# A decoder layer on one core: split loads at the first stages, one store of the normalised rows, another order of SyncE's loads and stores, VectorE in attention's last sums

**Trace summary.** The page is one execution under the profiler, slowest core; times in us unless marked ns, Lnnn a source line. Parts: engine busy times, 40 slices in busy tenths (PEclk is TensorE's granted clock), DMA queues, the critical chain, the costliest instruction groups (busy, mean ns, idle before and its releaser), DMA issues. The chain is left out here.

```text
span 3097.6 us, 42919 instructions
## 1 busy us (share of the span) xinstructions
PE 2919.1 (94%) x15944; PEld 1707.3 (55%) x15944; DVE 1803.8 (58%) x3438; ACT 1512.7 (49%) x2860; POOL 1591.6 (51%) x662
## 2 busy tenths in 40 slices
PE   7979999999999999999999999996859999999996
PEld 6867555554455554555554555533645666555653
DVE  3357788875588874778865888801642333233333
ACT  2122456666566666566666566663224333443332
POOL 0000276889567899568897578897531110111110
PEclk9989899999999999999999999997979999999998
DMA  5548445558544569444578344463882110111000
GB/s 193 190 152 267 111 118 138 126 117 192 140 111 110 124 132 210 117 112 114 124 155 175 114 114 113 113 154 90 323 275 76 55 55 19 37 55 55 28 28 14
DMA packets 142342, 383.03 MB, mean 124 GB/s; under 512 B 12192, under 2 KB 29088, under 8 KB 120640
## 3 DMA queue, kind: packets, MB, share of 16 engines
q0 software_dynamic: 26512, 184.83, 24.8%
q1 hardware_dynamic: 109328, 185.30, 20.5%
q10 hardware_dynamic: 6304, 10.26, 1.0%
HBM read 122.98 MB, written 79.17 MB: 65 GB/s over the span
## 5 line engine op out<-in xcount | busy, mean ns | idle before, releaser
L1020 ACT ACTIVATE pT<-s_bank 128x512 f32<-128x512 f32 (+5 forms) x2176 | 1083.9, 579 | 678.2 <-PE s_bank L1180 507.2
L1039 DVE TENSOR_REDUCE row_max<-m_bank 128x1 f32<-128x512 f32 (+4 forms) x2240 | 1250.3, 622 | 255.9 <-PE m_bank L1133 156.3
L959 POOL TENSOR_TENSOR part_sum<-part_sum,pT 128x2048 f32<-128x2048 f32 x236 | 1113.2, 4717 | 87.8 <-ACT pT L1020 79.6
L1180 PE MATMUL s_bank<-q_sb,k_sb 104*128 104x512 f32 (+3 forms) x2176 | 845.3, 412 | 19.4 <-ACT pT L1020 14.2
L1133 PE MATMUL m_bank<-k_sb,q_sb 96*128 96x512 f32 (+4 forms) x2240 | 850.1, 411 | 8.0 <-DVE den L1066 2.8
L1133 PEld LDWEIGHTS m_bank<-k_sb,q_sb 96*128 96x128 f32 x2240 | 430.6, 196 | 221.6 <-DVE row_max L1039 149.7
L1180 PEld LDWEIGHTS s_bank<-q_sb,k_sb 104*128 104x128 f32 x2176 | 412.0, 192 | 205.5 <-ACT pT L1020 114.4
L1197 PE MATMUL o_bank<-pT,v_sb 128*32 128x512 f32 (+5 forms) x4352 | 505.2, 582 | 0.0
L1575 POOL TENSOR_TENSOR f_var_eps<-f_mean_var,eps 128x4 f32<-128x4 f32 x8 | 1.6, 201 | 567.2 <-DVE f_mean_var L1735 567.2
L959 POOL TENSOR_TENSOR part_sum<-pT 128x2048 f32<-128x2048 f32 x28 | 127.7, 4561 | 248.3 <-ACT pT L1020 204.6
L1197 PEld LDWEIGHTS o_bank<-pT,v_sb 128*32 128x32 f32 (+1 forms) x4352 | 114.1, 110 | 232.3 <-ACT pT L1020 120.9
(11 more groups left out here) (187 smaller groups left out, 3387.4 us busy)
## 6 DMA issues: line engine op xcount, KB each, us to landing
moved_sum<-pT POOLq DMA_DIRECT2D x168, 1024.0 KB, 7.1
q_sb<-qT_hi SPq DMA_DIRECT2D x64, 256.0 KB, 5.1
k_sb<-kT_hi SPq DMA_DIRECT2D x48, 256.0 KB, 7.2
x_in<-in_x SPq DMA_DIRECT2D x8, 1024.0 KB, 9.4
qT_hi<-q_hi SPq DMA_DIRECT2D x8, 1024.0 KB, 4.3
qT_lo<-q_lo SPq DMA_DIRECT2D x8, 1024.0 KB, 7.4
q_sb<-qT_lo SPq DMA_DIRECT2D x32, 256.0 KB, 4.7
aT<-o_sb ACTq DMA_DIRECT2D x32, 256.0 KB, 5.7
```

Of the source, the lines that this page charges most:

```text
L959: pool.tensor_tensor(total, pT[:, slot(S - 1), :, q0:] if j and kt == 1 else total, pT[:, slot(S), :, q0:], ALU.add).then_inc(pool_added, 1)
L1020: act.activation(pT[0:rows, slot(S), h, q0:], s_bank[(HG * S + h) % S_RING][0:rows, q0:], ACT.Exp, scale=SCALE).then_inc(exp_done, 1)
L1039: dve.tensor_reduce(row_max[:, j % 2, r, h, c:c + 1], m_bank[p % M_BANKS][:, 0:n], AX_X, ALU.max).then_inc(unit_max, 1)
L1180: mm = pe.matmul(out[:, q0:], k_sb[0:R_END, h, at:at + P], q_sb[j % QBUFS][0:R_END, h, q0:], start=True, stop=kt < 4 * j)
```

**Timings so far.**

| | before |
| --- | --- |
| time, median of 3 runs (lowest to highest) | 3097.92 us (3094.03 to 3099.81) |
| profiled execution: its time, its span | 3099.21 us, 3097.6 us |
| mean granted TensorE clock | 0.966 |
| PE busy in 2130 to 2300 us (output projection), clock | 115.19 of 170 us, 0.84 |
| PE busy in 2300 to 2345 us (entry of the feed-forward), clock | 28.54 of 45 us, 0.76 |
| PE busy in 2440 to 2533 us (one feed-forward block), clock | 91.80 of 93 us, 1.00 |
| transfers in 2130 to 2300 us | 254 GB/s, 0.72 of the DMA engines' time |

**Computes.**

```python
h   = layernorm(x)
q, k, v = h @ Wq.T + bq, ctx @ Wk.T + bk, ctx @ Wv.T + bv        # 16 heads of 32
s   = where(key <= query, q @ k.T * 32 ** -0.5, -inf)            # per head
x   = x + softmax(s) @ v @ Wo.T + bo
n   = layernorm(x)
c   = sigmoid(n @ W_enc + b_enc) @ W_s2c + b_s2c                 # 512 -> 1024 -> 64
gate = top 2 of softmax(c @ Wr + br) over 8 experts, normalised
y   = sum_e gate[e] * (relu(c @ W1[e] + b1[e]) @ W2[e] + b2[e])  # 64 -> 512 -> 64
out = x + layernorm(sigmoid(y @ W_c2s + b_c2s) @ W_dec + b_dec) * ln_g + ln_b
```

**Modification.** Keys and values: `Wk` and the first block of `ctx` are loaded and split in quarters, by two queues, and the first product takes each quarter as it comes; the constants are built inside this stage. `Wq` is split here too, and `x` is loaded two blocks ahead. Attention: for the last query block of the last head group, VectorE makes the additions to `part_sum` from key tile 18 on, and the last multiplication by the inverse denominators; ACT no longer waits for the last store. Output projection: the splits of `Wo` and of the first block go by quarters; `x1` has two buffers; the normalised rows are stored once, unsplit, as `nT`; SyncE's program has no loop and another order; `W_dec` is no longer loaded here but, in halves, by the feed-forward stage through the tile of `x1`, while the small weights, `W1` and the first encoder input are loaded here. Feed-forward: `x` is loaded unsplit into two buffers `x_f` and split into the single `x_hi`, `x_lo`; GpSimd's power `expd` stands ahead of its additions to `xb`; the gates are spread two jobs later.

```diff
--- keys and values
-                sp.dma_start(w_in[:, 0], wkT.rearrange("(c p) n -> p c n", p=P)).then_inc(w_loaded[0], 16)
-                sp.dma_start(c_in[:, 0], ctxT[:, 0:BLK].rearrange("(c p) n -> p c n", p=P)).then_inc(c_loaded[0], 16)
-                sp.dma_start(w_in[:, 1], wvT.rearrange("(c p) n -> p c n", p=P)).then_inc(w_loaded[1], 16)
+                for c in range(DC):
+                    sp.dma_start(w_in[:, 0, c], wkT[c * P:(c + 1) * P, :]).then_inc(wk_c_loaded[c], 16)
+                sp.dma_start(w_in[:, 1], wvT.rearrange("(c p) n -> p c n", p=P)).then_inc(wv_loaded, 16)
...
+                build_constants(pool)
...
-                for w, hi in enumerate((wk_hi, wv_hi)):
-                    act.wait_ge(w_loaded[w], 16)
-                    act.activation(hi[:, :, :], w_in[:, w], ACT.Copy).then_inc(w_hi_ready, 1)
-                    if w == 0:
-                        act.wait_ge(c_loaded[0], 16)
...
+                for c in range(DC):
+                    act.dma_start(c_in[:, 0, c], ctxT[c * P:(c + 1) * P, 0:BLK]).then_inc(wk_c_loaded[c], 16)
+                for c in range(DC):
+                    act.wait_ge(wk_c_loaded[c], 32)
+                    act.activation(wk_hi[:, c], w_in[:, 0, c], ACT.Copy).then_inc(w_hi_ready, 1)
+                    act.activation(c_hi[:, 0, c], c_in[:, 0, c], ACT.Copy).then_inc(c_hi_ready, 1)
+                act.wait_ge(wv_loaded, 16)
+                act.activation(wv_hi[:, :, :], w_in[:, 1], ACT.Copy).then_inc(w_hi_ready, 1)
...
+                    if isinstance(b, int) and b == 1:
+                        act.wait_ge(wq_loaded, 16)
+                        act.wait_ge(w_lo_ready, DC + 1)
+                        act.activation(wq_hi[:, :, :], raw[:, :, :], ACT.Copy).then_inc(wq_split, 1)
...
+                for c in range(DC):
+                    dve.wait_ge(w_hi_ready, c + 1)
+                    dve.tensor_tensor(wk_lo[:, c], w_in[:, 0, c], as_f32(wk_hi[:, c]), ALU.subtract).then_inc(w_lo_ready, 1)
+                    dve.wait_ge(c_hi_ready, c + 1)
+                    dve.tensor_tensor(c_lo[:, 0, c], c_in[:, 0, c], as_f32(c_hi[:, 0, c]), ALU.subtract).then_inc(c_lo_ready, 1)
+                dve.wait_ge(w_hi_ready, DC + 1)
+                dve.tensor_tensor(wv_lo[:, :, :], w_in[:, 1], as_f32(wv_hi[:, :, :]), ALU.subtract).then_inc(w_lo_ready, 1)
...
+                    if isinstance(b, int) and b == 1:
+                        dve.wait_ge(wq_split, 1)
+                        dve.tensor_tensor(wq_lo[:, :, :], raw[:, :, :], as_f32(wq_hi[:, :, :]), ALU.subtract).then_inc(wq_split, 1)
...
-                pe.wait_ge(w_lo_ready, 1)
...
-                    pe.wait_ge(c_lo_ready, DC * (b + 1))
+                    first_block = isinstance(b, int) and b == 0
+                    if not first_block:
+                        pe.wait_ge(c_lo_ready, DC * (b + 1))
...
+                        if first_block and n == DC:
                             if first_block and n == 0:
+                                pe.wait_ge(w_lo_ready, c + 1)
+                                pe.wait_ge(c_lo_ready, c + 1)
--- queries
-                    if prepare_next:
-                        hold(sp, xn_ready, 4 * b, passed)
-                        sp.dma_start(x_in[1 - u][:, :, :], x[bass.ds((b + 1) * BLK, BLK), :].rearrange(
-                            "(t p) n -> p t n", p=P)).then_inc(x_loaded[1 - u], 16)
+                    if not isinstance(b, int) or b < QB - 2:
+                        hold(sp, xn_ready, 4 * (b + 1), passed)
+                        sp.dma_start(x_in[u][:, :, :], x[bass.ds((b + 2) * BLK, BLK), :].rearrange(
+                            "(t p) n -> p t n", p=P)).then_inc(x_loaded[u], 16)
+                    if isinstance(b, int) and b == 0:
+                        spread_rows(sp)
--- attention
+LAST_ADDS = 18
+def vector_adds(g, j, kt):
+    return (g, j) == (NG - 1, QB - 1) and kt >= LAST_ADDS and pool_adds(j, kt)
...
-                    if pool_adds(j, kt):
+                    if pool_adds(j, kt) and not vector_adds(g, j, kt):
                         add(S, g, s, j, kt)
...
-                normalise(NG - 1, QB - 1)
...
-                for i in range(2):
-                    act.wait_ge(a_stored[i], 16 * NG * QB // 2)
...
+                def add_last(S, g, s, j):
+                    reach(dve, exp_done, HG * (S + 1))
+                    reach(dve, pool_added, PO * g + PO_BEFORE[s])
+                    dve.tensor_tensor(part_sum[:, j % 2], part_sum[:, j % 2], pT[:, slot(S)], ALU.add).then_inc(pool_added, 1)
...
+                    if vector_adds(g, j, kt):
+                        add_last(S, g, s, j)
...
+                reach(dve, rden_ready, QB * NG)
+                reach(dve, o_copied, QB * NG)
+                dve.tensor_tensor(o_sb[:, (QB - 1) % 2], o_sb[:, (QB - 1) % 2], den[:, :], ALU.mult).then_inc(a_ready, 1)
--- output projection
-                    hold(sp, w_lo_ready, n + 1, passed)
+                    hold(sp, w_lo_ready, DC + n, passed)
...
                 sp.dma_start(bo_all[:, :], bo.partition_broadcast(P)).then_inc(bias_loaded, 16)
-                def store(b, u, before):
-                    rows = bass.ds(b * BLK, BLK)
+                def load_x(b):
+                    u = b % 2
+                    if b:
+                        reach(sp, x1_ready, 4 * (b - 1))
+                        sp.dma_start(x_in[u][:, :, :], x[b * BLK:(b + 1) * BLK, :].rearrange("(t p) n -> p t n", p=P)).then_inc(x_loaded[u], 16)
+                def load_a(b):
+                    u = b % 2
+                    hold(sp, a_stored[u], 16 * (QB // 2 * (NG - 1) + b // 2 + 1), passed)
+                    hold(sp, a_lo_ready, DC * (b - 1), passed)
+                    sp.dma_start(a_in[u][:, :, :], aT[:, b * BLK:(b + 1) * BLK].rearrange("(c p) n -> p c n", p=P)).then_inc(a_loaded[u], 16)
+                def store(b):
+                    u = b % 2
                     hold(sp, x1_ready, 4 * (b + 1), passed)
-                    sp.dma_start(x1_dram[rows, :].rearrange("(t p) n -> p t n", p=P), x1[:, :, :]).then_inc(x1_stored, 16)
-                    if isinstance(b, int) and b in (2, QB - 1):
-                        load_piece(1 if b == 2 else 2)
-                def store_t(b, u, before):
-                    cols = bass.ds(b * BLK, BLK)
-                    hold(sp, t_lo_ready, DC * (b + 1), passed)
-                    sp.dma_start(xT_hi[:, cols].rearrange("(c p) n -> p c n", p=P), as_f32(t_hi[:, :, :])).then_inc(t_stored, 16)
-                    sp.dma_start(xT_lo[:, cols].rearrange("(c p) n -> p c n", p=P), as_f32(t_lo[:, :, :])).then_inc(t_stored, 16)
-                    if isinstance(b, int) and b == QB - 2:
-                        load_piece(3)
-                        hold(sp, a_lo_ready, DC * QB, passed)
-                        hold(sp, t_stored, 32 * (QB - 2), passed)
-                        load_behind(sp)
-                def load(b, u, before):
...
-                    if not isinstance(b, int) or b > 1:
-                        hold(sp, a_lo_ready, DC * (b - 1), passed)
...
-                        hold(sp, x1_ready, 4 * (b - 1), passed)
...
-                blocks(sp, load, store, store_t)
-                hold(sp, x1_stored, 16 * QB, passed)
-                hold(sp, t_stored, 32 * QB, passed)
+                    sp.dma_start(x1_dram[b * BLK:(b + 1) * BLK, :].rearrange("(t p) n -> p t n", p=P), x1[:, u]).then_inc(x1_stored[u], 16)
+                def store_n(b):
+                    hold(sp, n_ready, DC * (b + 1), passed)
+                    sp.dma_start(nT[:, b * BLK:(b + 1) * BLK].rearrange("(c p) n -> p c n", p=P), n_sb[:, :, :]).then_inc(n_stored, 16)
+                load_x(1)
+                load_piece(0)
+                load_a(2)
+                for b in range(QB):
+                    if b == QB - 1:
+                        load_first(sp)
+                    store(b)
+                    if b + 2 < QB:
+                        load_x(b + 2)
+                    if b + 3 < QB:
+                        load_a(b + 3)
+                    if b:
+                        store_n(b - 1)
+                    if b == 2:
+                        load_piece(1)
+                    if b == 3:
+                        load_small(sp)
+                hold(sp, w_lo_ready, DC + len(later_weights), passed)
+                load_hidden(sp)
+                store_n(QB - 1)
...
+                        if isinstance(b, int) and b == 0:
+                            act.activation(wo[:, c], raw[:, c], ACT.Copy).then_inc(w_hi_ready, 1)
                         act.activation(a_hi[:, u, c], a_in[u][:, c], ACT.Copy).then_inc(a_hi_ready, 1)
...
+                def copy_n(b, u, before):
+                    reach(act, n_stored, 16 * b)
+                    if isinstance(b, int) and b == QB - 1:
+                        high_first(act)
                     for c in range(DC):
```

(163 more changed lines are left out.)

201 lines of the change are left out of this document (86 added, 115 removed).

**Estimate beforehand.** Outside attention the prediction took TensorE (PE), the busiest engine, to lose time standing still at the seams between stages. Savings 6 + 9 + 7 + 12 + 12 + 22 - 5 = 63 us gave 3035 us, 80% range 3010 to 3062.

**Outcome.** The kernel now needs 2.8% less time.

The changed kernel takes 3010.25 us, the median of four runs (3007.17 to 3013.57); the kernel before, run beside it, takes 3098.86 us (3094.03 to 3105.87). The ratio is 0.9715, with a 95% interval of 0.9694 to 0.9735: 88.6 us less. The profiled execution took 3007.17 us and has a span of 3005.5 us, 92.1 us under the span before.

What follows compares the result with a forecast made beforehand.

Steps and rivals of the forecast that it cites:

- Start, 6 us: Start of the kernel: quarter loads bring the first product forward by about 6 us, of a 16.6 us wait.
- Queries, 9 us: Query stage: splitting Wq and loading x ahead saves about 9 us.
- Attention's end, 7 us: Attention's last sums: VectorE ends them with additions of 2.3 us instead of GpSimd's, so 7 of 9.3 us go.
- Start of the output projection, 12 us: Output projection starts about 12 us sooner, no longer behind the bias, the whole split of Wo and the last store.
- Inside the output projection, 12 us: One normalised array stored instead of two, loads ahead of stores in SyncE's program: about 12 of 20 us of a_lo go.
- Entry of the feed-forward, 22 us: Feed-forward entry: about 22 of 27 us go, with weights and first input in place, leaving the last block's normalisation chain.
- Feed-forward, 5 us lost: Feed-forward splits x itself: each next block's first encoding waits about 0.8 us, seven blocks, 5 us lost.
- the rival: Feed-forward splits also hold up c_parts, 10 us per block, output projection stays transfer-bound: 3105 us; chance of slower 0.03.

**Why the prediction was right in direction and 26 us short.**

The forecast was 3035 us, from 63 us of savings, with a range of 3010 to 3062; 3010.25 us were measured, 88.6 us less than before. That the time still lies in the range, by 0.25 us with two of its four runs outside, is luck. The main cause is what the forecast named: PE stood still at the seams between the stages, and does so no longer. PE's idle time fell from 178.5 to 100.7 us, 77.8 of the 92.1 us between the two profiled executions. The largest part lies at the output projection and the entry of the feed-forward stage: with the first stages and attention's last sum put back as they were, the kernel was still 63.4 us faster than before (ratio 0.9798, 0.9771 to 0.9825).

What the forecast missed has two parts. It counted idle time alone, and 14.3 of the 92.1 us are busy time: PE ran the same 15944 products in 2904.8 instead of 2919.1 us, at a mean granted clock of 0.978 instead of 0.966. In five other kernels, which each undo a part of the change, PE was busy for 2900.3 to 2909.7 us. (Some 5 of the 14.3 us may be chance: with the first stages put back, the old programs for keys and values and for the queries kept PE busy 2.3 and 2.9 us less than in the kernel before.) And of idle time it expected 63 us, where 77.8 went.

Term by term, forecast against the trace:

- **Start, 6 us: 9.4.** The first product came at 7.2 us instead of 16.6, although it then waited twice more for a quarter, for 1.6 us; of idle time 7.8 us went.
- **Queries, 9 us: 13.5.** Of the idle ahead of the query products 3.4 us went, and all of a wait of 5.8 us for the normalised rows behind them: 9.2 us, as forecast. The other 4.3 are busy time, which was not counted. The rows by windows of the first 21 us of query products, before and after, show 0.74 and 0.93 for the clock and 6.0 us of idle before:

```profile
179.00:200.00 21.00, 15.03 (x53) 12.53 (x54) 8.54 (x19) 3.98 (x7) 1.22 (x2) 0.74 0.45 114
```

```profile
164.00:185.00 21.00, 21.00 (x94) 17.47 (x95) 14.23 (x31) 6.78 (x11) 2.44 (x4) 0.93 0.58 144
```

  How much of the 4.3 us the idle time caused is open: with the first stages put back, the old query program, with a longer wait of 7.6 us, had 2.9 us less of other time than in the kernel before (102.3 against 105.2).

- **Attention's end, 7 us: 6.7.** VectorE's additions took 2.29 us each, GpSimd's 4.72 on average.
- **Start of the output projection, 12 us: 10.8.** Of the wait ahead of the first product 6.1 of 16.8 us are left; what the bias, the split by quarters and the last store each gave was not tried. The first quarter's subtraction took VectorE 0.69 us, begun while GpSimd was idle, and the other three 1.35, 1.77 and 1.78 us with GpSimd subtracting beside them (the row gives least, median and most of the four in ns):

```profile
L1402 DVE TENSOR_TENSOR wo_w<-raw,wo_w x4: 693/1559/1775, 2104.6 to 2108.7; 128x512 fp32r<-128x512 f32 x4
```

- **Inside the output projection, 12 us: 18.5.** The forecast let 12 of the 20 us of waits for `a_lo` inside the stage go; 18.9 went (19.7 before, 0.8 after), and 2.6 came as new waits for the residual's sum (0.9 before, 3.5 after). That is 16.3 us of idle time; the other 2.2 are busy time. With the normalised rows stored twice, the stretch took 120.7 us instead of 109.5; the same program took up to 111.4 us in other kernels, so 9.3 to 11.2 of the 18.5 us came back. With `x1` in one buffer it took 112.3 us, too near to 111.4 to show that the buffer carries anything. The order of the loads, which the forecast names too, was not tried by itself.
- **Entry of the feed-forward, 22 us: 28.0.** Of the 27.3 us of waits that the forecast counted, 23.2 went (18.6 and 8.7 before, 4.1 after), about as forecast; the wait ahead of the last transposes fell by another 2.5 (6.6 before, 4.1 after), and the rest is busy time. With the small weights and `W1` loaded at the entry again, 8.6 came back; with the last stores waited for, 5.7; with the rows stored twice, 3.9. If these add, 9.8 us remain. They may lie with what the stage's end no longer does, the two splits of `W_dec` and the second split of the rows among it; this was not tried.
- **Feed-forward, 5 us lost: 3.4 won.** This step was wrong, not only mis-sized. The forecast let each next block's first encoder product wait 0.8 us for the split of `x` (seven such waits are 5.6 us; it put down 5). In a block after, the rows that matter are the last products of `c`, the copies and subtractions of the split, and the next encoder product:

```profile
2352.23 2.73 PE L1849 MATMUL acc<-sT,ws 128*128 128x512 f32 x6
...
2353.01 2.18 ACT L1650 ACTIVATE f_x_hi<-f_x 128x512 fp32r<-128x512 f32 x4
2353.66 2.50 DVE L1706 TENSOR_TENSOR f_x_lo<-f_x,f_x_hi 128x512 fp32r<-128x512 f32 x4 [2.88 <-ACT f_x_hi L1650]
2354.50 0.69 PE L1829 MATMUL ring<-f_x_hi,we_hi 128*128 128x512 f32 x1
```

The same place in a block before:

```profile
2440.89 2.73 PE L1784 MATMUL acc<-sT,ws 128*128 128x512 f32 x6
...
2443.07 0.79 PE L1764 MATMUL ring<-f_x_hi,we_hi 128*128 128x512 f32 x1
```

From the start of the last `c` products to the next encoder product it took 2443.07 - 2440.89 = 2.18 us before and 2354.50 - 2352.23 = 2.27 us after. Those products cover the first quarter of the split but for 0.1 us; over all seven blocks this way is 2.17 to 2.18 us before and 2.18 to 2.35 us after. The wait for the gates went from 4.2 us in six pieces to 2.6 us in one, the last block's; what won the other 1.8 us of the 3.4 was not tried. So the rival, splits that hold up the feed-forward by 10 us a block while the output projection stays bound by its transfers, had nothing under it. (Its 3105 us are the forecast plus 70; without the 12 us that it denies the projection, and without counting the 5 us of splits twice, its terms give 3112.)

The page GPSIMD Engine Reference of the Trainium skill, section 3.1, gives 4497 ns for GpSimd and 2293 ns for VectorE for an addition of 2048 float32 elements a partition; the trace agrees, with 4715 and 2292 ns. The Trainium skill's page SBUF — State Buffer, section "Who interferes with whom", says that a VectorE instruction with two SBUF inputs contends with a GpSimd instruction that reads SBUF; the subtractions of 0.69 us that took 1.35 to 1.78 agree with it. That was not tried by itself.

**What to carry to other kernels.**

List the waits of the engine that does most, seam by seam, and add up first to last start of each stage: seams in series should add, and a run with half of the change tests it (here seams worth 32.0 us in the trace were worth 26.0 in the medians). Add a term for the busy time that shrinks with the idle time: here it was 14.3 of 92.1 us. At a seam look for four things: loads issued only when the stage begins, a store whose landing the stage's end waits for, a split that is done whole where a quarter would start the product, and an array stored in two forms where the reader can make the second. A split that moves into a busy stage cost nothing here because it fitted under products that run anyway; find such products in the timeline before pricing it.

**What the runs showed of the hardware that was not expected.**

- A second 1 MB store for each of eight blocks cost 9.3 to 11.2 us inside a stage that used 0.84 of the DMA engines' time without it, 1.2 to 1.4 us a block.
- In the output projection of the kernel before, raising the clock from 0.87 to 1.00 over the first 21 us by filler products shortened the way to its last product by only 0.6 us. At the queries 10.1 us were saved where 5.8 us of idle went, but the old query program alone differed by 2.9 us outside that wait between executions.
- VectorE's subtraction of 128x512 from SBUF took 0.69 us alone and 1.35 to 1.78 us beside GpSimd's.
- The attention stage, with the same program, differed by up to 9.4 us between profiled executions.
